# Reordering the opening of a two-layer sequence kernel: logits by quarters, norm and residual sums later

### What is the reference?

```python
xn = _layernorm(x)
x = x + _L0_attn_ref(xn, ...) + _L0_ffn_ref(xn, ...)    # layer 0
xn = _layernorm(x)
x = x + _L1_attn_ref(xn, ...) + _L1_ffn_ref(xn, ...)    # layer 1

# _L0_attn_ref (a selective state-space model)
Xn = layernorm(X) * ln_g + ln_b
X_main = silu(conv(Xn @ W_up1.T) + conv_b)              # 4 taps, 256 channels
pp = X_main @ W_ll.T + b_ll
delta = softplus(pp[..., :D]);  Bm, Cm = the other 32 columns of pp
A = -exp(A_log);  A_bar = exp(delta * A);  B_bar = (A_bar - 1) / (delta * A) * (delta * Bm)
H_t = A_bar_t * H_{t-1} + X_main_t * B_bar_t;  Y_t = C_t . H_t
out = X + (Y * silu(Xn @ W_up2.T)) @ W_down.T + b_down

# _L0_ffn_ref (each of 8 experts takes its 512 best tokens)
scores = softmax(xt @ Wr)
G, idx = top_k(scores.T, 512)
```

### What does the change do?

TensorE transposes and multiplies the logits one quarter at a time between the taps of the first block, and runs eight extra 128x128 products of the identity with itself, whose result nobody reads. The places where it counts for the search lie one step later, and the transpose for the bias row moves from block 0 to block 1. ScalarE normalises one quarter instead of four ahead of its first activations; the other three, and the rates (`rates`), go between the parts of block 0. GpSimd adds its two residual sums behind the first two pieces of `less_rest`. VectorE's clearing of the thresholds moves into a wait.

```diff
             softmax_less_max(E0, "pe_done", 1, bank[7][:, 0:P].rearrange("p (t e) -> p t e", t=NT), "smax0")
+            dve.wait_ge(S["ps_free"], 8)
+            link(V.memset(thr[:, :], 0))
             softmax_scale(E0, 1)
...
-            dve.wait_ge(S["ps_free"], 8)
-            link(V.memset(thr[:, :], 0))
...
+            def keep_warm(n, o):
+
+                for _ in range(n):
+                    pe.matmul(o[:, 0:P], ident[:, :], ident[:, :], start=True, stop=True)
+
             def opening(g):
 
                 if g == 1:
+                    keep_warm(2, bank[6])
                     turn_z(1)
+                    logits0(0)
                 if g == 2:
+                    logits0(1)
                     turn_z(2)
-                    logits0(0)
+                if g == 3:
                     turn_z(3)
-                    for q in range(1, 4):
-                        logits0(q)
+                    logits0(2)
+                if g == 4:
+                    logits0(3)
...
-            COUNT_AT = (7, 10, 13, 16, 19, 22, 25, 28, 31, 34, 37, 40, 43, 46, 49)
+            COUNT_AT = (8, 11, 14, 17, 20, 23, 26, 29, 32, 35, 38, 41, 44, 47, 50)
...
-                if g == 52:
+                if g == 53:
                     count_ties(0)
                     count_ties(1)
...
                     if j == 0 and q == 0:
+                        keep_warm(3, bank[6])
                         turn_z(0)
+                        keep_warm(3, bank[6])
...
-                    if c == 1:
+                    if c == 3:
                         pe.wait_ge(S["brow_sb"], 1)
...
                 if j == 0:
                     pe.wait_ge(S["ld_late"], 7 * 16)
+                    pe.wait_ge(S["dve_link"], dve_at["smax0"])
+                if j == 1:
                     pe.wait_ge(S["act_link"], 9)
-                    pe.wait_ge(S["dve_link"], dve_at["smax0"])
+                    pe.wait_ge(S["sp_free"], 2)
                     pe.transpose(bank[7][:, 0:P], brep[:, :], ident[:, :]).then_inc(S["brow_ps"], 1)
...
-            for q in range(2):
-                first_norm(q)
+            first_norm(0)
             act.wait_ge(S["dve_link"], dve_at["smax0"])
             nc.scalar.activation(sc[:, :, 0:E0], sc[:, :, 0:E0], ACT.Exp).then_inc(S["sm_exp"], 1)
-            for q in range(2, 4):
-                first_norm(q)
-            act.wait_ge(S["ld_late"], 7 * 16)
...
+            def rates():
+
+                act.wait_ge(S["ld_late"], 7 * 16)
...
                 if j == 0:
+                    first_norm(1)
+                if j == 1:
                     act.wait_ge(S["brow_ps"], 1)
                     nc.scalar.activation(brow[:, :], bank[7][:, 0:P], ACT.Copy).then_inc(S["brow_sb"], 1)
                 if j < NC - 1:
                     size_parts(j)
+                    if j == 0:
+                        first_norm(2)
                     size_exps(j)
                 if j == 0:
+                    rates()
+                    first_norm(3)
                     rows_now(0)
...
-            pool.wait_ge(S["norm2_ready"], 4)
-            pool.wait_ge(S["cnt_in"], 1)
-            nc.gpsimd.tensor_tensor(acc[:, :, :], acc[:, :, :], xn[:, :, :], ALU.add).then_inc(S["sum_ready"], 1)
...
             diagonals(0)
-            pool.wait_ge(S["brow_sb"], 1)
-            pool.wait_ge(S["sum_ready"], 1)
-            nc.gpsimd.tensor_tensor(acc[:, :, :], acc[:, :, :], brow[:, None, :].broadcast_to([P, NT, P]), ALU.add
-                                    ).then_inc(S["bias_in"], 1)
...
             for c in range(2):
                 less_rest(c)
+            pool.wait_ge(S["norm2_ready"], 4)
+            pool.wait_ge(S["cnt_in"], 1)
+            nc.gpsimd.tensor_tensor(acc[:, :, :], acc[:, :, :], xn[:, :, :], ALU.add).then_inc(S["sum_ready"], 1)
             pool.wait_ge(S["psd_ready"], 8)
             diagonals(1)
+            pool.wait_ge(S["brow_sb"], 1)
+            pool.wait_ge(S["sum_ready"], 1)
+            nc.gpsimd.tensor_tensor(acc[:, :, :], acc[:, :, :], brow[:, None, :].broadcast_to([P, NT, P]), ALU.add
+                                    ).then_inc(S["bias_in"], 1)
             for c in range(2, 6):
                 less_rest(c)
```

More of the change, by code:

```diff
@@ L1732, in _ @@
             link(nc.scalar.activation(ltri[:, :], cfs[:, 257:385], ACT.Copy))
-            for q in range(2):
-                first_norm(q)
+            first_norm(0)
             act.wait_ge(S["dve_link"], dve_at["smax0"])
             nc.scalar.activation(sc[:, :, 0:E0], sc[:, :, 0:E0], ACT.Exp).then_inc(S["sm_exp"], 1)
-            for q in range(2, 4):
-                first_norm(q)
-            act.wait_ge(S["ld_late"], 7 * 16)
[L1741 to L1747, removed]
+            def rates():
+                act.wait_ge(S["ld_late"], 7 * 16)
+                link.more(nc.scalar.activation(inva[:, :, :], nega[:, :, :], ACT.Exp, scale=-1.0))
+                link.more(nc.scalar.activation(invat[:, :], invat[:, :], ACT.Exp, scale=-1.0))
+                link(nc.scalar.activation(brep[:, :], ones_f, ACT.Copy, scale=colv[:, C_DN:C_DN + 1]))
+                link.more(nc.scalar.activation(nega[:, :, :], nega[:, :, :], ACT.Exp))
+                link.more(nc.scalar.activation(inva[:, :, :], inva[:, :, :], ACT.Copy, scale=-1.0))
+                link(nc.scalar.activation(invat[:, :], invat[:, :], ACT.Copy, scale=-1.0))
+                link(nc.scalar.activation(nega[:, :, :], nega[:, :, :], ACT.Copy, scale=-1.0))
             def rows_now(b):
```

### What did one profiled run look like?

The page is one execution under the profiler, slowest core; times in us unless marked ns, Lnnn a source line. Parts: engine busy times, 40 slices in busy tenths (PEclk is TensorE's granted clock), DMA queues, the critical chain, the costliest instruction groups (busy, mean ns, idle before and its releaser), DMA issues.

```text
span 561.4 us, 14195 instructions
## 1 busy us (share of the span) xinstructions
PE 501.7 (89%) x4743; PEld 359.5 (64%) x4744; DVE 405.5 (72%) x1007; ACT 326.6 (58%) x794; POOL 366.9 (65%) x333
## 2 busy tenths in 40 slices
PE   2999987869999999999899999896799899999980
PEld 0733445546667676666566776453567899999970
DVE  6456649898989999999982345588676766666664
ACT  2687679757898988987234335056755444444420
POOL 3278685778799999999786777602667145455550
PEclk9999996879999999999999999997999899999995
DMA  7899923070642615527526546797111222222107
GB/s 222 141 181 346 295 90 90 8 289 5 218 137 94 229 20 219 148 100 245 170 58 178 175 151 204 214 369 259 44 47 55 53 52 57 61 60 54 50 10 224
DMA packets 70639, 78.93 MB, mean 141 GB/s; under 512 B 18225, under 2 KB 56232, under 8 KB 67642
## 3 DMA queue, kind: packets, MB, share of 16 engines
q1 hardware_dynamic: 63850, 65.28, 37.4%
q0 software_dynamic: 5392, 11.76, 8.5%
q10 hardware_dynamic: 1344, 1.18, 0.7%
HBM read 56.65 MB, written 22.59 MB: 141 GB/s over the span
## 4 chain that ended last, share of the span: by engine, by line
PE 72%; DVE 14%; DMA 4%; issue 4%; ACT 3%; POOL 1%; SPq 1%; DVEq 0%; POOLq 0%; ACTq 0%
PE banks L1203 10%; PE banks L1213 10%; PE banks L1667 9%; PE banks L1654 8%; PE banks L1430 5%; PE banks L1290 5%; PE banks L1364 3%; DVE arena L571 3%; PE banks L1130 2%; PE banks L1394 2%; PE banks L1450 2%; PE banks L1507 2%; PE banks L1154 1%; DVE hbuf L769 1%; PE banks L1188 1%
## 5 line engine op out<-in xcount | busy, mean ns | idle before, releaser
L2117 POOL TENSOR_TENSOR arena<-arena,bd 128x512 f32<-128x512 f32 x121 | 153.5, 1296 | 26.2 <-DVE arena L571 20.4
L571 DVE TENSOR_TENSOR_SCAN arena<-banks,arena 128x256 f32<-128x256 f32 x256 | 154.9, 668 | 10.0 <-PE banks L1203 9.9
L1791 ACT ACTIVATE arena<-delta,nega 128x256 f32<-128x256 f32 x256 | 109.8, 497 | 29.1 <-PE banks L1213 20.2
L2213 POOL DMA_INDIRECT pair_rows<-w1b,xnT x48 | 50.1, 1044 | 58.3 <-DVE w1b L858 51.2
L1667 PE MATMUL banks<-arena,hbuf 128*128 x384 | 54.7, 285 | 0.7 <-issue 0.2
L1654 PE MATMUL banks<-xsT,xm 128*128 128x128 f32 x384 | 51.1, 276 | 0.8 <-DVE acc L832 0.8
L1667 PEld LDWEIGHTS banks<-arena,hbuf 128*128 128x128 f32 x384 | 46.5, 191 | 3.5 <-issue 2.0
L1654 PEld LDWEIGHTS banks<-xsT,xm 128*128 128x128 f32 x384 | 46.6, 192 | 1.4 <-DVE acc L832 1.0
L1203 PE MATMUL banks<-xnT,xnw 44*128 44x172 f32 x384 | 39.8, 343 | 6.0 <-DVE arena L571 3.4
L2161 POOL DMA_INDIRECT expert_rows<-gate,zbuf x32 | 35.2, 1099 | 14.8 <-issue 8.8
L1879 ACT ACTIVATE hbuf<-banks,colv 128x512 f32<-128x512 f32 x32 | 22.0, 688 | 37.5 <-PE banks L1290 36.8
(11 more groups left out here) (313 smaller groups left out, 989.7 us busy)
## 6 DMA issues: line engine op xcount, KB each, us to landing
bd<-c_rows SPq DMA_DIRECT2D x16, 1024.0 KB, 9.1
expert_rows<-blank SPq DMA_DIRECT2D x8, 1024.0 KB, 9.1
xnT<-expert_rows SPq DMA_DIRECT2D x4, 1024.0 KB, 5.1
bd<-in_w SPq DMA_DIRECT2D x4, 1024.0 KB, 13.9
arena<-in_w SPq DMA_DIRECT2D x4, 1024.0 KB, 14.2
slots_in<-blank POOLq DMA_DIRECT2D x1, 3120.0 KB
xnT<-slots_in SPq DMA_DIRECT2D x48, 65.0 KB
xnw<-expert_rows SPq DMA_DIRECT2D x3, 1024.0 KB
```

The lines of the kernel that those rows point to most:

```text
L571: m = V.tensor_tensor_scan(ring[:, s, r, :], dw_view(s)[:, 2 * (s % 2) + r, :], ring[:, s, r, :], 0.0, ALU.add, ALU.mult)
L1791: m = nc.scalar.activation(ring[:, s, r, :], delta[:, half(s), bass.ds(b * L, L)], ACT.Exp, scale=negs[:, half(s), n:n + 1])
L2117: nc.gpsimd.tensor_tensor(ring[:, s, :, :], ring[:, s, :, :], c_view(par, s), ALU.mult).then_inc(S["z_pool"], 1)
L2213: nc.gpsimd.indirect_dma_start(out=yd, out_offset=bass.IndirectOffsetOnAxis(ap=xs[:, u, P:P + 1].bitcast(I32), axis=0), in_=ys[:, u % 4, : ...
```

### How long did it take before?

| | us |
|---|---|
| time, median of 3 runs (all: 565.52, 565.35, 562.91) | 565.35 |
| the profiled execution's own time | 563.26 |
| its span in the trace | 561.4 |
| TensorE busy in the span | 501.7 (89%) |
| VectorE busy | 405.5 (72%) |
| ScalarE busy | 326.6 (58%) |
| GpSimd busy | 366.9 (65%) |
| TensorE busy, 0 to 14 us | 2.87 |
| TensorE busy, 14 to 28 us | 12.99 |
| TensorE busy, 28 to 42 us | 13.87 |
| share of the chain of waits by engine | PE 72%, DVE 14%, DMA 4%, issue 4%, ACT 3%, POOL 1% |

### What happened to the run time?

Slower: a run takes 1.3% more time than it did.

The changed kernel takes 567.91 us (median of 13 executions, 565.46 to 571.61) against 564.26 us (13 executions, 557.07 to 568.79) for the kernel before on the same chip. The ratio is 1.0128, with a 95% interval of 1.0093 to 1.0163: slower by about 1.3%. The ratios of this document leave out executions over 1.5% above the fastest one of the same kernel, as disturbed (here five of the 13 before and none of the 13 after), so a ratio can differ from that of the two medians, which here is 1.0065.

A forecast was written before the change was run, and what follows sets the result against it. TensorE was taken to set the pace, almost without a gap from 26 us until the third block's step sizes. The sum, 5 less 0.7 less 1.3, about 3 us, gave 562.4 us, range 559.2 to 566.2.

The forecast's parts named there:

- about 5 us: TensorE's opening: 0.86 us gap, about 1.0 on second tap's pair, 2.0 on ten products, about 1 on logits.
- 0.7 for throwaway products: TensorE's opening: the added throwaway products were said to cost 0.5 to 1 us, entered in the sum as 0.7.
- 1.3 for a wait on ScalarE: Second block: ScalarE becomes late and TensorE waits for it, taking back 1 to 2 us, entered as 1.3.
- whatever delays it earlier is carried to the end: TensorE runs almost without a gap from 26 us until the third block's step sizes, so earlier delays reach the end.
- just fit: GpSimd loses its lead, but its last piece was done at 79.59 us, with the scan starting ten us later.
- the way to the slow side: Half pace until about 34 us, logits 3 us later, GpSimd's last piece past 85 us: 568 us; chance of slower 0.13.

The follow-up runs named there:

- The second trace of the changed kernel: The changed kernel run again with no edit, on another chip: 567.79 us against 563.48 us for the kernel before, ratio 1.0097; the trace is its fastest execution, 563.10 us.

### Why was the prediction wrong?

The forecast was 562.4 us, slightly faster, and the kernel became slower: 567.9 against 564.3 us, ratio 1.0128 (1.0093 to 1.0163).

**What held.** The opening was forecast to give TensorE about 5 us, less 0.7 for throwaway products and 1.3 for a wait on ScalarE, 3 us in all. That wait, said to be 1 to 2 us, was 1.89, and TensorE's counts for the ties came 4.6 us earlier with all of it paid: at this point the gain was larger than forecast.

**The step that failed: "whatever delays it earlier is carried to the end", and so the sum of "about 3 us".** It took a gain of TensorE in the opening for a gain of the kernel. The gain had to pass places where the next work waits for something else, and in the profiled execution these did not move forward with it.

- *Ties and first scan.* GpSimd was said to "just fit", because its last piece ended ten microseconds before the scan. Only its end was judged, and not what VectorE does beside it. With the rates made late by ScalarE, GpSimd stood idle until 39.6 us, lost its lead, and its last pieces (two of them behind the one that the forecast looked at) fell into VectorE's tie steps, which had moved to 77 to 82 us; four of these steps each ended within 0.15 us behind an operation of GpSimd. The way from the tie reduction to the next masked piece took 4.96 us where it had taken 2.22 (77.06 to 82.02 against 81.67 to 83.89), and the first scan came 2.2 us earlier and not 4.6. The second trace of the changed kernel shows the same, with the first scan at 86.87 us.
- *The last expert's rows.* TensorE reached them 2.0 us earlier, and GpSimd's last store of rows was issued 1.3 us earlier, but it took 3.86 us to land where it had taken 2.48, and the load back started at 360.75 us where it had been 360.66. The wait grew from 1.50 to 3.64 us, and the eight throwaway products behind it (sixteen records) took 8.59 us, at a granted clock of 0.59 from 364 to 368 us, where they had taken 7.13 at 1.00. They held up transposes whose input was ready almost as early as before (370.80 against 370.64 us). A lead of 2.0 us became a lag of 1.6.
- *The last reload.* The kernel's last load of rows took 7.11 us from issue to landing, where it had taken 6.12, and the end came 2.3 us later than before.

In the second trace of the unmodified change the lead passed the last expert's rows (2.3 us at 369 us) and was lost behind them: 1.4 us near 430 to 437 at a granted clock of 0.69 (0.99 before), 0.8 in the last reload. So the places differ from execution to execution; that the gain does not arrive is common to both.

**The main cause of the loss, as far as the runs show it, is the reordering of ScalarE and GpSimd.** Done alone it took the kernel from 564.3 to 569.9 us (1.0106, 1.0063 to 1.0149), about as much as the whole change: TensorE waited 2.15 us for ScalarE in the second block, GpSimd was idle for the rates until 45.4 us, and the first scan came 3.7 us later. TensorE's opening alone made no gain (566.6 us, 1.0045, 0.9998 to 1.0093). With both, the first scan came 2.2 us earlier in the profiled execution than before the change, so there the loss shows only behind it, and that the reordering causes it there is inferred from the run of that half and not seen in the trace. With four more throwaway products before the last expert's rows the changed kernel took 564.2 us, where it took 567.8 without them on the same chip. That is more than the 1.5 us that the products behind the wait got back, and the same four gained nothing in the kernel before (563.6 against 564.0) or with ScalarE and GpSimd reordered alone (1.0116, against 1.0106 without), so how much of the loss that wait carries isn't shown.

**What the forecast named as the way to the slow side** was an opening at half pace to 34 us with the last remainder past 85 us, 568 us. The time came out there, but in the profiled execution not by that way: TensorE was at full pace from 12.5 us and the last remainder ended at 79.5. Its first part was seen in one other execution, with five throwaway products added ahead of the scans: a wait of 1.20 us in the opening was followed by eight records in 5.62 instead of 3.68 us, the last remainder ended at 83.6 us, and the first scan began at 91.4.

**What stays open.** Both profiled executions of the changed kernel were the fastest of their sets (565.5 and 563.1 us, with medians of 567.9 and 567.8), so the typical one has no trace. The intervals of the two halves overlap, so a cost of TensorE's opening isn't excluded. The fill of the expert's wait gained 0.5 us, not 3.5, where four throwaway products had also been put into the opening (566.1 against 566.6). How often the opening falls to half pace isn't known beyond one of the four traces that have it. The last reload took 6.12 and 6.22 us in the two traces of the kernel before and of the kernel before with only the fill added, 6.96 and 6.16 in the two with ScalarE and GpSimd reordered alone, and 6.89 to 8.26 in all seven with TensorE's new opening; no edit touches it, and the reason isn't known. Why the last store of rows takes longer when it is issued earlier was not tried, and the kernel before varies by 3 us on the way from the scans to that place (its last expert's products began at 348.5 us in one trace, and at 345.5 with only the fill added), so the accounts of single executions stand with that reserve. And the fill before the first scans, which raised the granted clock from 84 to 98 us from 0.62 to 0.98, left the kernel at 571.0 us (four executions), so nothing speaks for the half pace there as the cause.

### What carries over to other kernels?

A gain on the engine that sets the pace is worth only what passes the next wait on something else: go down the timeline to the next two or three such waits, and ask of each whether what ends it moves forward too. When work moves between engines, judge a helper engine not only by when it ends but by which instructions of another engine it will run beside. And where a kernel fills a wait with throwaway work of a fixed length, an earlier arrival makes that wait longer; throwaway work behind the wait can also end after the data that the next real work needs, and then it is itself what that work waits for.

### What did the runs show of the hardware?

Small VectorE operations with both inputs in SBUF took three to four times as long beside GpSimd: 0.25 to 1.04, 0.23 to 0.97 and 0.29 to 0.93 us for 128x128 elements, each ending about 0.1 us behind an operation of GpSimd. The operation between them with one input in PSUM took 0.29 us in both kernels, and again with ScalarE and GpSimd reordered alone, where it ran from 84.23 us inside a GpSimd operation from 84.09 to 85.36. The Trainium skill, in "SBUF — State Buffer", section "Who interferes with whom", says that a VectorE instruction with two SBUF inputs contends with a GpSimd instruction that reads SBUF, that the port pair the two share is an exclusive lock, and that issue order decides who blocks. The trace agrees, by those numbers and those ends.

The granted clock behind a wait is not settled by the wait's length alone in these rows: the eight dense products behind the last expert's rows took 7.13 us behind waits of 0.64, 1.50, 2.05 and 3.72 us, and behind 2.02, 2.81, 3.40 and 3.64 us they took 8.83, 8.83, 8.83 and 8.59. The mean granted clock of an execution of the changed kernel went roughly with its time, 0.953 at 565.5 us and 0.937 at 571.3.
